# Layer norms whose mean and variance come from one statistics instruction for two tokens

## The diff under test

Norms `n0` to `n3` get their mean and variance from `bn_stats`. One such instruction reads two tokens' channels interleaved (first channel of both, second channel of both, and so on) and writes three numbers each for its even and its odd elements: their count, their mean, and the sum of their squared distances from the mean. Four instructions do the 8 tokens of an image, without waiting for one another. The buffer of squares goes away for these norms; the sum, the square and the second sum go with it. The subtraction of the mean now follows the statistics, and ScalarE may take the root as soon as they are written.

```diff
     def __init__(self, a, name, groups, width, eps, squares=None):
         self.groups, self.width, self.eps = groups, width, eps
-        self.squares = a.sb(name + "_squares", [P, groups, width]) if squares is None else squares
-        self.mean = a.sb(name + "_mean", [P, groups])
-        self.var = a.sb(name + "_var", [P, groups])
+        self.squares = squares
+        if squares is None:
+            self.stats = a.sb(name + "_stats", [P, groups, 3])
+            self.mean, self.var = self.stats[:, :, 1], self.stats[:, :, 2]
+        else:
+            self.mean = a.sb(name + "_mean", [P, groups])[:, :]
+            self.var = a.sb(name + "_var", [P, groups])[:, :]
...
+    def center_pairs(self, dve, st, y, x, nth):
+        pairs = self.stats[:, :, :].rearrange("p (n two) s -> p n (two s)", two=2)
+        for n in range(self.groups // 2):
+            ins = dve.bn_stats(pairs[:, n, :], x[:, 2 * n:2 * n + 2, :].rearrange("p t c -> p c t"))
+        ins.then_inc(self.var_ready, 1)
+        dve.wait_ge(self.var_ready, nth + 1)
+        st.link(dve.scalar_tensor_tensor(y, per_channel(self.mean, self.width), -1.0, x, ALU.mult, ALU.add))
...
     def vector(self, dve, st, y, x, nth, y_ready, meanwhile=None):
-        self.center(dve, st, y, x)
+        self.center_pairs(dve, st, y, x, nth)
...
-                n2.center(dve, st2, y[:, :, :], image(b))
+                n2.center_pairs(dve, st2, y[:, :, :], image(b), b)
...
-                n3.center(dve, st3, y4[:, :, :], image(b))
+                n3.center_pairs(dve, st3, y4[:, :, :], image(b), b)
```

More of the change, by code:

```diff
@@ L362, in center @@
         w = self.width
-        st.link(dve.tensor_reduce(self.mean[:, :], x, X, ALU.add))
-        st.link(dve.scalar_tensor_tensor(y, per_channel(self.mean[:, :], w), -1.0 / w, x, ALU.mult, ALU.add))
+        st.link(dve.tensor_reduce(self.mean, x, X, ALU.add))
+        st.link(dve.scalar_tensor_tensor(y, per_channel(self.mean, w), -1.0 / w, x, ALU.mult, ALU.add))
         st.link(dve.tensor_tensor(self.squares[:, :, :], y, y, ALU.mult))
-        dve.tensor_reduce(self.var[:, :], self.squares[:, :, :], X, ALU.add).then_inc(self.var_ready, 1)
+        dve.tensor_reduce(self.var, self.squares[:, :, :], X, ALU.add).then_inc(self.var_ready, 1)
+    def center_pairs(self, dve, st, y, x, nth):
[5 more added lines that the diff above has]
+        st.link(dve.scalar_tensor_tensor(y, per_channel(self.mean, self.width), -1.0, x, ALU.mult, ALU.add))
     def scale(self, dve, st, y, nth, y_ready):
@@ L381, in scalar @@
         act.wait_ge(self.var_ready, nth + 1)
-        act.activation(self.root[:, :], self.var[:, :], ACT.Sqrt, bias=self.eps, scale=1.0 / self.width).then_inc(self.root_ready, 1)
+        act.activation(self.root[:, :], self.var, ACT.Sqrt, bias=self.eps, scale=1.0 / self.width).then_inc(self.root_ready, 1)
 class LoopSteps:
```

## What the kernel has to compute

```python
def _ln_c(v, eps=1e-06):
    m = jnp.mean(v, axis=-1, keepdims=True)
    s = jnp.var(v, axis=-1, keepdims=True)
    return (v - m) / jnp.sqrt(s + eps)
# _ln_t is the same with eps=1e-05

x = x + _L0_conv_ref(_ln_c(x), L0_conv_gamma)         # channel attention
t = t + _L0_ffn_ref(_ln_t(t), ...)                    # mixture of 16 experts, best 2 of a token
x = x + _L1_conv_ref(_ln_c(x), L1_conv_kernel)        # 3 x 3 convolution with +1/-1 weights
t = t + _L1_ffn_ref(_ln_t(t), ..., edge_index)        # graph attention over 262144 edges, then experts
```

## Baseline

| what | value |
|---|---|
| time, median of 3 runs | 1488.99 us (1487.77 to 1489.02) |
| span of the profiled execution (the one time recorded for it) | 1488.5 us |
| VectorE busy | 1114.6 us (75%), 2698 instructions |
| GpSimd busy | 875.7 us (59%) |
| TensorE matmuls busy | 833.4 us (56%) |
| ScalarE busy | 453.3 us (30%) |
| chain that ended last | GpSimd 38%, issue 12%, VectorE 2%, DMA 1% of the span |

### Profiler output for the unedited kernel

The page is one execution under the profiler, slowest core; times in us unless marked ns, Lnnn a source line. Parts: engine busy times, 40 slices in busy tenths (PEclk is TensorE's granted clock), DMA queues, the critical chain, the costliest instruction groups (busy, mean ns, idle before and its releaser), DMA issues.

```text
span 1488.5 us, 36530 instructions
## 1 busy us (share of the span) xinstructions
PE 833.4 (56%) x13362; PEld 653.3 (44%) x13362; DVE 1114.6 (75%) x2698; ACT 453.3 (30%) x810; POOL 875.7 (59%) x891
## 2 busy tenths in 40 slices
PE   0322333319999935652999945666666646635431
PEld 0222332217777735652343323555555545534431
DVE  6999889987888848977766656666666656687787
ACT  0232332306555527851333311221221212212110
POOL 0045455555777750001777777777777777777770
PEclk9955555558989967775999975555555555555555
DMA  7100000012222241003010000111111111111110
GB/s 165 28 22 22 23 26 27 27 54 58 62 60 59 60 128 54 2 30 37 11 10 10 10 10 11 12 12 12 12 15 12 12 12 12 12 25 12 25 25 15
DMA packets 82062, 45.71 MB, mean 31 GB/s; under 512 B 59719, under 2 KB 75887, under 8 KB 81650
## 3 DMA queue, kind: packets, MB, share of 16 engines
q0 software_dynamic: 27632, 19.12, 7.5%
q1 hardware_dynamic: 52210, 22.36, 7.0%
q10 hardware_dynamic: 2064, 2.10, 0.7%
HBM read 28.10 MB, written 15.93 MB: 30 GB/s over the span
## 4 chain that ended last, share of the span: by engine, by line
POOL 38%; issue 12%; DVE 2%; DMA 1%; PE 0%; POOLq 0%; DVEq 0%; ACT 0%
POOL edges_rows L338 38%; DMA table<-edges_rows 1%; DVE all_stack L2239 0%; POOLq L76 0%; DVE edges_work L1936 0%; DVE all_stack L2241 0%; DMA edges_rows<-table,edges_src 0%; PE edges_acc L2508 0%; PE edges_acc L2489 0%; PE edges_acc L2497 0%; DVE all_x_sb L2242 0%; DVE all_x_sb L2243 0%; DVE edges_rows L1928 0%; DVE edges_work L1932 0%; DVE edges_as_sb L1939 0%
## 5 line engine op out<-in xcount | busy, mean ns | idle before, releaser
L338 POOL DMA_INDIRECT edges_rows<-table,edges_src x576 | 566.5, 984 | 175.6 <-issue 175.6
L194 DVE TENSOR_TENSOR sorting_keys<-sorting_keys 128x512 f32<-128x512 f32 (+2 forms) x370 | 209.9, 608 | 6.0 <-ACT sorting_keys L319 2.5
L730 POOL DMA_INDIRECT x_rows<-mixture_sent,mixture_slot x128 | 139.8, 1093 | 126.3 <-DVE mixture_slot L790 87.8
L735 POOL DMA_INDIRECT y_rows<-mixture_yt,mixture_xin x144 | 156.2, 1085 | 59.7 <-issue 36.2
L2558 ACT ACTIVATE edges_hotT<-edges_h 128x1024 bf16<-128x1024 bf16 x72 | 69.8, 1021 | 319.6 <-PE edges_h L2451 319.6
L1074 PE MATMUL mixture_bank<-mixture_xT,sorting_w_part 128*128 128x128 bf16 x864 | 108.6, 233 | 8.9 <-issue 3.8
L1074 PEld LDWEIGHTS mixture_bank<-mixture_xT,sorting_w_part 128*128 x864 | 82.9, 102 | 32.4 <-issue 16.6
L2508 PE MATMUL edges_acc<-edges_term_parts,edges_work 128*128 128x20 bf16 x1728 | 51.8, 179 | 69.8 <-DVE edges_term_parts L1860 69.8
L2508 PEld LDWEIGHTS edges_acc<-edges_term_parts,edges_work 128*128 128x128 bf16 x1728 | 49.4, 104 | 77.3 <-issue 77.1
L2489 PE MATMUL edges_acc<-edges_end_parts,edges_work 128*128 128x4 bf16 x1728 | 51.1, 166 | 51.0 <-DVE edges_end_parts L1860 51.0
L2489 PEld LDWEIGHTS edges_acc<-edges_end_parts,edges_work 128*128 128x128 bf16 x1728 | 49.1, 104 | 56.7 <-issue 56.7
(11 more groups left out here) (479 smaller groups left out, 2058.8 us busy)
## 6 DMA issues: line engine op xcount, KB each, us to landing
edges_rows<-table,edges_src POOLq DMA_INDIRECT x576, 2.4
mixture_xin<-x_rows SPq DMA_DIRECT2D x144, 49.0 KB, 2.2
all_eo<-y_rows SPq DMA_DIRECT2D x6, 512.0 KB, 7.3
y_rows<-mixture_yt,mixture_xin POOLq DMA_INDIRECT x144, 2.4
sorting_w<-in_L_ffn_w_dram SPq DMA_DIRECT2D x4, 512.0 KB, 8.4
x_rows<-mixture_sent,mixture_slot POOLq DMA_INDIRECT x128, 2.3
out_dram<-all_x_sb SPq DMA_DIRECT2D x8, 256.0 KB
constants_src_i<-in_L_ffn_edge_index_dram SPq DMA_DIRECT2D x1, 1024.0 KB, 4.9
```

Source lines behind the costliest of these rows:

```text
L194: self.st.mark(dve.tensor_tensor(target[half], source[0], source[1], (ALU.min, ALU.max)[half]))
L338: pool.indirect_dma_start(to, None, rows, where).then_inc(done, 16)
L730: pool.indirect_dma_start(x_rows, bass.IndirectOffsetOnAxis(ap=slot[g % 2][:, c, t:t + 1], axis=0), now[c][:, t, :], None).then_inc(scatte ...
L735: pool.indirect_dma_start(y_rows, bass.IndirectOffsetOnAxis(ap=xin[j % XB][:, ROWX - 2:ROWX - 1].bitcast(U32), axis=0), yt[j % YB][:, :], ...
```

## Timing with the edit

Change in run time: -1.7%.

The changed kernel takes 1464.00 us (median of 5 runs, 1462.34 to 1464.74) against 1488.99 us before (5 runs, 1487.77 to 1489.32): 25.0 us less, a ratio of 0.9833 with a 95% interval of 0.9822 to 0.9845. The profiled execution took 1464.74 us, and its span is 1462.9 us.

A forecast was written before the change was run, and what follows sets the result against it. The prediction took VectorE to set the pace in the attention part and convolution, ahead of an untouched graph part. Gains of 15 us (attention) and 9 us (convolution) sum to 24 us, giving 1465 us, range 1455 to 1477.

The forecast's parts named there:

- The attention part gives its whole gain: Attention part: sixteen norms give 15 us, all counted, since the sort steps filling VectorE's waits stay the same and move earlier.
- A norm saves 0.9 to 1.0 us: Each of 32 norms: loses 2.06 us of sum, square and second sum, gains about 1.15 us of statistics; 30 us in all.
- the price of the four statistics instructions: In each norm: four instructions over 128 elements at 0.29 us each, 1.15 us, perhaps a little less.
- VectorE sets the pace in the convolution, and its gain shrinks from 15 to 9 us as ScalarE nears its limit: Convolution: VectorE busy 46.04 of 50 us paces; the full 15 us would bring ScalarE, 75% busy, near its limit; 9 counted.
- The graph part only starts earlier: Graph part, from the table's write on a chain of GpSimd gathers: untouched, so it starts earlier by what is gained before.
- The root on ScalarE runs beneath the subtraction of the mean: In each norm: the mean's subtraction now follows the variance, so ScalarE's root runs beneath it; no separate size given.
- The way to the other side, a statistics instruction of 0.6 us, slowed by its strided reading: In the norms: four instructions cost 2.4 us against 2.06 removed, 11 us more work, about 1499 us; slower given 0.05.

## Review

### Why the prediction was right in its sum and wrong about the convolution

The main cause of the measured 25 us is VectorE time taken out of a stretch in which VectorE sets the pace: the attention part ended 17.6 us earlier in the trace, and with the new norms there alone the whole kernel went from 1487.83 to 1472.14 us. The rest came from the convolution, where the sixteen norms saved as much VectorE time, 18.2 us, and only 7.7 us of it reached the end.

- **The attention part gives its whole gain.** Held, within what the runs can tell: in the traces 17.6 of 18.2 us reached the end of that part, and 17.4 were still there when the last expert's tile was worked off; between the medians, with the new norms in that part alone, it is 15.7 us.
- **A norm saves 0.9 to 1.0 us.** The mechanism held, the size was off: a norm saves 1.14 us. The step that was mis-sized is the price of the four statistics instructions, put at 1.15 us. One takes 0.28 us, but they run in 0.88 us together (0.91 us to the start of the next instruction), so they start 0.20 us apart. For one alone, the Trainium skill's page "VectorE: DVE Perf Modes", section "The TRN2 errata — SBUF-src ops pay a fixed extra latency per instruction", has (N+151)/0.96 ns for an fp32 two-tensor operation, which makes an estimate of 291 ns at 128 elements; the trace's 281 to 283 ns for the statistics agree within 4%. The same page's section "The DRAIN you can't avoid" says that leaving out the semaphores between chained operations saves nothing, and adds that a next operation that isn't held starts earlier. This trace shows the second, 0.20 us from start to start where operations of 128 elements that wait for each other start 0.32 us apart; where the page differs, the measurement decides.
- **VectorE sets the pace in the convolution, and its gain shrinks from 15 to 9 us as ScalarE nears its limit.** This step failed, though its number came near: 7.7 us arrived, of 18.2. It read the pace from busy shares. VectorE was 92% busy and ScalarE 75%, but the steady steps, from the third image's convolution to the sixth's, already ran at the pace of a ring, a loop in which each piece of work waits for the one before it: TensorE's convolution of 5.6 to 7.1 us, the next image's transposes queued behind it, and six copies on ScalarE. From a convolution's end to the next one's start these steps took 6.28 us before and after the change. VectorE is not in that ring. Its own step with the old norms, 12.26 us where it does set the pace (with the ring cut short), was almost as long as the ring's, 12.65 us on average, so it looked like the limit. ScalarE is not full either: after the change it was no busier (36.31 us of 50 against 37.49), and VectorE's wait for ScalarE's roots grew from 2.0 to 10.0 us.

  With six of the convolution's norms put back to the old form, 6.8 us of VectorE work, the kernel took 1465.08 us; 5.1 us of the work went into VectorE's wait for the roots, and what was lost, 1.6 us, was lost ahead of the third convolution and not in the steady steps. With the ring cut short (three taps and one shifted copy instead of nine and three, so that part of the convolution is left out) the sixteen norms moved the write of the graph's table by 17.5 us, against 6.8 us with the full ring; the kernel took 1464.63 us with the old and 1444.47 us with the new.

  What did arrive in the convolution came from where VectorE was late: ahead of the first convolutions (the third starts 21.8 us earlier, so 4.4 us more than the experts' end had brought), in the step in which VectorE also searches the graph's lanes (from 16.4 to 14.0 us) and after the start of the last convolution (2.6 us, of which 1.4 us is that convolution itself, shorter at a higher granted clock: 0.74 against 0.58). Convolutions that were longer at a lower clock took 1.5 us back.
- **The graph part only starts earlier.** Held: the table is written 25.3 us earlier, and the span is 25.6 us shorter.
- **The root on ScalarE runs beneath the subtraction of the mean.** Held in the attention part, where VectorE waited 0.3 us for the roots of all sixteen norms; not in the convolution, where the roots queue among ScalarE's copies.
- **The way to the other side, a statistics instruction of 0.6 us, slowed by its strided reading.** It didn't come: 0.28 us for 128 elements. (The time given for that case, 1499 us, is a slip of the sum: 1489 and 11 us make 1500.)

The predicted 1465 us stands beside 1464.0 because, by the traces, two errors nearly cancel: 2.6 us too little for the attention part and 1.3 us too much for the convolution. The medians split the 25.0 us another way, 15.7 us for the attention part alone and so some 9 for the rest, so the sizes of the two errors are known to some 2 us only. That 9 us was counted for the convolution and 7 to 9 arrived is luck: it was reached from a limit, ScalarE's busy share, that did not come.

### What to carry to other kernels

Ask of each stretch what closes its repeating step, and look at how long the step is from start to start: an engine that is 92% busy need not pace it, when two others form a ring of the same length. What is saved on such an engine can turn up as a wait, here for a root queued among another engine's copies; it was worth nearly its full price, 17.5 of 18.2 us, only with the ring cut short. When several short instructions replace one long one, price them by their distance in a row, not by the duration of one alone.

### What the runs showed of the hardware

The statistics instruction read its elements alternately from two tokens 256 bytes apart and was as fast, 281 to 283 ns for 128 elements, as a reduction of 128 elements, 286 ns. The same 144 matmuls of a convolution took 4.36 us in the changed kernel's second image, which followed the first without a wait, and 7.08 us in the fifth, ahead of which TensorE had idled 4.49 us; the granted clock of the two stretches is 1.00 (the 2.4 GHz level) and 0.58 (mostly the 1.2 GHz level):

```profile
593.94:601.02 7.08, 7.08 (x148) 7.08 (x149) 6.11 (x13) 4.22 (x7) 0.00 (x0) 0.58 0.01 2
...
555.35:559.71 4.36, 4.36 (x146) 4.24 (x143) 4.06 (x11) 1.00 (x3) 0.00 (x0) 1.00 0.03 6
```

A convolution behind the same wait of 4.49 us did not always run that slowly: the changed kernel's sixth took 5.67 us at 0.75. As the rest of a steady step was 6.28 us each time, the clock showed in the whole step: with a convolution of 5.59 us, at 0.76 (the fifth of the kernel before), it took 11.87 us, and with one of 7.08 us, at 0.58, 13.35 us. A change that raises the clock there was not tried.
